# A decoder layer on one core: the loop body written three times, each with another order of the same calls

## The diff under test

The one loop becomes three, over j from -6 to 4, from 5 to 9, and from 10 to 15, on all five engines. Each body calls what the iterations in it need, once each, in an order of its own; SyncE's iteration 9 has an order of its own too. WARM, the rings and all functions that are called stay as they are. After the loops a few calls change places as well. Of TensorE, the head of each body, then GpSimd and SyncE, cut to their core:

```diff
@@ TensorE
-        for j in range(-6, NB):
-            turn_s(t[0])
-            turn_s(t[1])
-            warm(bb, "turn_x2")
...
-            turn_attn(bb)
-            up(t[0])
-            turn_x3(d - 1)
-            turn_s(t[2])
-            turn_s(t[3])
-            project(bb)
-            up(t[1])
-            turn_max(a)
-            route(c)
-            turn_x(l)
-            max_scores(a + 1, 0)
-            down(t[0])
-            rank(c)
-            up(t[2])
-            turn_p(d, 0)
-            down(t[1])
-            warm(bb, "turn_p")
-            turn_x2(bb)
-            turn_p(d, 1)
-            down(t[2])
-            warm(bb, "rank")
-            turn_p(d, 2)
-            turn_p(d, 3)
-            cross_scores(bb, 0)
...
+        for j in range(-6, 5):
+            key_side(n)          # first unit of the iteration
+            value_side(n)
+            turn_attn(bb)
+            turn_x3(d - 1)
+            project(bb)
+            turn_max(a)
+            route(c)
+            turn_x(l)
+            key_side(n)          # second unit
+            value_side(n)
+            rank(c)
+            max_scores(a + 1, 0)
+            warm(bb, "turn_p")
+            turn_p(d, 0)
+            turn_x2(bb)
+            warm(bb, "rank")
+            turn_p(d, 1)
+            turn_p(d, 2)
+            cross_scores(bb, 0)
+            turn_p(d, 3)
+            qk(l)
+            key_scores(a, 0)
+            key_scores(a, 1)
...
+        for j in range(5, 10):
+            turn_attn(bb)
+            turn_x3(d - 1)
+            warm(bb, "turn_x2")
+            turn_max(a)
+            project(bb)
+            route(c)
+            turn_x(l)
+            max_scores(a + 1, 0)
+            rank(c)
+            turn_p(d, 0)
+            warm(bb, "turn_p")
+            turn_x2(bb)
+            turn_p(d, 1)
+            turn_p(d, 2)
+            turn_p(d, 3)
+            cross_scores(bb, 0)
...
+        for j in range(10, NB):
+            turn_s(t[0])
+            turn_s(t[1])
+            turn_attn(bb)
+            up(t[0])
+            turn_s(t[2])
+            turn_x3(d - 1)
+            up(t[1])
+            project(bb)
+            turn_max(a)
+            route(c)
+            up(t[2])
+            turn_x(l)
+            down(t[0])
+            rank(c)
+            turn_p(d, 0)
+            down(t[1])
+            turn_x2(bb)
+            max_scores(a + 1, 0)
+            turn_p(d, 1)
+            max_scores(a + 1, 1)
+            turn_p(d, 2)
+            down(t[2])
+            key_scores(a, 0)
+            turn_p(d, 3)
+            cross_scores(bb, 0)
...
@@ GpSimd, iterations 5 to 9
-            rest_a(bb)
-            mask_keep(bb)
-            weigh_p(d, 0)
-            root_b(bb, 0)
-            weigh_p(d, 1)
-            scatter(c)
-            weigh_experts(c)
-            sub_max(d + 1, 0)
-            split_rest(l)
-            name_tokens(c + 2)
-            root_a(l + 1)
-            sub_max(d + 1, 1)
-            add_bo(bb)
-            root_b(d, 1)
-            split_w1(e)
+            rest_a(bb)
+            mask_keep(bb)
+            weigh_p(d, 0)
+            root_b(bb, 0)
+            weigh_p(d, 1)
+            add_bo(bb)
+            scatter(c)
+            sub_max(d + 1, 0)
+            name_tokens(c + 2)
+            split_rest(l)
+            root_a(l + 1)
+            weigh_experts(c)
+            sub_max(d + 1, 1)
+            root_b(d, 1)
+            split_w1(e)
@@ SyncE, iterations 5 to 8
-            load_w1(e)
-            load_x(l + 1)
-            load_keys(bb + 1)
-            store_parts(l)
-            store_w1(e)
-            load_stacks(l)
-            load_values(d + 1)
+            load_w1(e)
+            load_x(l + 1)
+            load_keys(bb + 1)
+            store_parts(l)
+            load_stacks(l)
+            store_w1(e)
+            load_values(d + 1)
```

More of the change, by code:

```diff
@@ L657, in tensor_program @@
                 value_side(n)
-            if j == -4:
-                fold(0, fxk, fxq)
-                fold(1, fxk, fxq)
             turn_attn(bb)
-            up(t[0])
             turn_x3(d - 1)
-            if j == -4:
-                vectors()
-            turn_s(t[2])
-            turn_s(t[3])
             if j == -2:
@@ L672, in tensor_program @@
             project(bb)
-            up(t[1])
             turn_max(a)
+            if j == -4:
+                fold(0, fxk, fxq)
+                fold(1, fxk, fxq)
+            if j == -4:
+                vectors()
             route(c)
@@ L679, in tensor_program @@
                 value_side(n)
+            rank(c)
             max_scores(a + 1, 0)
-            down(t[0])
+            warm(bb, "turn_p")
[10 more added lines that the diff above has]
+            max_scores(a + 1, 1)
+            cross_scores(bb, 1)
+            max_scores(a + 1, 2)
+            cross_out(d)
+            key_scores(a, 2)
+            max_scores(a + 1, 3)
+            times_v(a, 0)
+            times_v(a, 1)
+            key_scores(a, 3)
+            key_scores(a, 4)
+            times_v(a, 2)
+            key_scores(a, 5)
+            times_v(a, 3)
+            key_scores(a, 6)
+            times_v(a, 4)
+            key_scores(a, 7)
+            times_v(a, 5)
+            max_scores(a + 1, 4)
+            times_v(a, 6)
+            max_scores(a + 1, 5)
+            values(a + 1)
+            times_v(a, 7)
+            max_scores(a + 1, 6)
+            turn_o(bb + 1)
+            if j == -4:
+                fold(2, fxv, fxo)
+                fold(3, fxv, fxo)
+                value_bias()
+            max_scores(a + 1, 7)
+        for j in range(5, 10):
+            l, a, bb, d, c = j + 4, j + 2, j + 1, j, j - 1
+            t = [tile_at(j, k) for k in range(5)]
+            turn_attn(bb)
[6 more added lines that the diff above has]
+            max_scores(a + 1, 0)
             rank(c)
-            up(t[2])
             turn_p(d, 0)
-            down(t[1])
             warm(bb, "turn_p")
@@ L700, in tensor_program @@
             key_scores(a, 2)
-            turn_s(t[4])
             cross_out(d)
             max_scores(a + 1, 3)
+            key_scores(a, 3)
             times_v(a, 0)
-            up(t[3])
-            key_scores(a, 3)
             times_v(a, 1)
-            down(t[3])
             key_scores(a, 4)
@@ L714, in tensor_program @@
             times_v(a, 4)
-            up(t[4])
             key_scores(a, 7)
+            max_scores(a + 1, 4)
             times_v(a, 5)
-            max_scores(a + 1, 4)
+            max_scores(a + 1, 5)
             times_v(a, 6)
-            max_scores(a + 1, 5)
             times_v(a, 7)
@@ L724, in tensor_program @@
             turn_o(bb + 1)
[L725 to L728, removed]
             max_scores(a + 1, 7)
-            down(t[4])
+        for j in range(10, NB):
+            l, a, bb, d, c = j + 4, j + 2, j + 1, j, j - 1
+            t = [tile_at(j, k) for k in range(5)]
+            turn_s(t[0])
[17 more added lines that the diff above has]
+            turn_p(d, 1)
+            max_scores(a + 1, 1)
+            turn_p(d, 2)
[3 more added lines that the diff above has]
+            cross_scores(bb, 0)
+            key_scores(a, 1)
+            qk(l)
+            cross_scores(bb, 1)
+            key_scores(a, 2)
+            max_scores(a + 1, 2)
+            cross_out(d)
+            max_scores(a + 1, 3)
+            times_v(a, 0)
+            key_scores(a, 3)
+            times_v(a, 1)
+            key_scores(a, 4)
+            times_v(a, 2)
+            key_scores(a, 5)
+            times_v(a, 3)
+            key_scores(a, 6)
+            times_v(a, 4)
+            key_scores(a, 7)
+            max_scores(a + 1, 4)
+            times_v(a, 5)
+            max_scores(a + 1, 5)
+            times_v(a, 6)
+            times_v(a, 7)
+            max_scores(a + 1, 6)
+            values(a + 1)
+            turn_o(bb + 1)
+            max_scores(a + 1, 7)
         f = [tile_at(NB, k) for k in range(BESIDE[NB])]
@@ L734, in tensor_program @@
         up(f[0])
+        up(f[1])
         turn_x3(NB - 1)
         route(NB - 1)
-        up(f[1])
         turn_s(f[2])
@@ L922, in weigh_second @@
             last.then_inc(sem["weighed_1"], 1)
-        for j in range(-6, NB):
+        for j in range(-6, 5):
             l, a, bb, d, c = j + 4, j + 2, j + 1, j, j - 1
             t = [tile_at(j, k) for k in range(5)]
-            if j == -2:
-                for n in range(4):
-                    key_keep(n)
             exp_a(a - 1, 7)
@@ L933, in scalar_program @@
             keep_v(a)
-            keep_s(t[0])
+            if j == -2:
+                for n in range(4):
+                    key_keep(n)
             apply_x3(d - 1)
-            keep_s(t[1])
             for n in UNITS.get(j, ())[0:1]:
@@ L940, in scalar_program @@
             keep_x3t(d - 1)
-            keep_s(t[2])
-            gelu(t[0])
             apply_a(l)
             keep_max(a)
-            keep_s(t[3])
```

(275 more changed lines are left out.)

## The computation

```python
x = x + attn(layernorm(x), W_q, W_k, W_v, W_out)        # 16 heads of 8
x = x + xattn(layernorm(x), ctx, ctx, mask, Wq, bq, Wk, bk, Wv, bv, Wo, bo)   # 16 heads of 64, 64 keys, masked
x = x + ffn(layernorm(x), w_router, w1, b1, w2, b2)     # top 2 of 8 experts, 128 -> 512 -> 128, gelu
```

## Baseline

| | |
|---|---|
| median of 3 runs | 762.36 us (757.57 to 762.79) |
| the profiled execution | 761.09 us, span 759.1 us, mean TensorE clock 0.917 |
| TensorE matmul busy | 630.1 us (83%) |
| VectorE busy | 538.6 us (71%) |
| GpSimd busy | 472.7 us (62%) |
| ScalarE busy | 407.5 us (54%) |
| chain that ended last | TensorE 47%, VectorE 21%, issue 8%, GpSimd 7%, DMA 6%, ScalarE 6% |

### Profiler output for the unedited kernel

How to read it: one execution, slowest core, us unless ns; L and a number is a source line. 1 busy time by engine, 2 the same in 40 slices (tenths; PEclk the granted TensorE clock), 3 DMA queues, 4 the chain that set the end, 5 groups by cost and what they waited for, 6 DMA issues and landing times.

```text
span 759.1 us, 15584 instructions
## 1 busy us (share of the span) xinstructions
PE 630.1 (83%) x5411; PEld 460.9 (61%) x5411; DVE 538.6 (71%) x1197; ACT 407.5 (54%) x751; POOL 472.7 (62%) x618
## 2 busy tenths in 40 slices
PE   3485979999999998897988979898998888899940
PEld 2462426575765756465564648575756677899940
DVE  8474577888878887877878866868677463666528
ACT  1115555656576564554745574766566633455524
POOL 1110252767768687786876845767677777676655
PEclk9676889999999998899989999999999998999975
DMA  4456557586784964726436475747324395498328
GB/s 170 91 122 223 123 154 175 159 216 141 209 199 139 224 153 107 185 64 162 102 96 151 144 193 157 178 153 184 104 78 155 122 305 169 148 316 294 100 81 268
DMA packets 103918, 123.61 MB, mean 163 GB/s; under 512 B 10102, under 2 KB 79870, under 8 KB 103841
## 3 DMA queue, kind: packets, MB, share of 16 engines
q1 hardware_dynamic: 98432, 113.76, 54.1%
q0 software_dynamic: 4544, 8.47, 3.3%
q10 hardware_dynamic: 864, 0.39, 0.2%
HBM read 74.76 MB, written 48.35 MB: 162 GB/s over the span
## 4 chain that ended last, share of the span: by engine, by line
PE 47%; DVE 21%; issue 8%; POOL 7%; DMA 6%; ACT 6%; SPq 3%; ACTq 0%; DVEq 0%; POOLq 0%
PE small L645 9%; DVE max_a L1130 7%; PE small L577 6%; PE sums L496 6%; PE big L342 3%; DMA k_stack<-parts_dram 3%; PE big L482 3%; PE big L344 3%; PE big L343 3%; DVE fold_w L1378 2%; PE small L563 2%; DVE buffer L1201 2%; PE big L458 2%; POOL buffer L1571 1%; ACT key_or_y L760 1%
## 5 line engine op out<-in xcount | busy, mean ns | idle before, releaser
L1130 DVE TENSOR_REDUCE max_a<-big 128x4 f32<-128x1024 f32 x100 | 119.2, 1218 | 52.1 <-PE big L458 52.1
L851 ACT ACTIVATE probs<-big 128x1024 f32<-128x1024 f32 x112 | 108.5, 1031 | 63.8 <-PE big L482 63.6
L1579 POOL TENSOR_TENSOR buffer<-buffer,rec_b 128x1024 f32<-128x1024 f32 x32 | 60.9, 1905 | 65.7 <-DVE rec_b L1221 65.7
L1616 POOL DMA_INDIRECT xs_dram<-xn,slots x64 | 64.9, 1015 | 50.0 <-DVE slots L1290 35.4
L496 PE MATMUL sums<-probs,v_cols 128*32 128x256 f32 x1024 | 84.9, 405 | 3.4 <-DVE max_a L1130 3.1
L1571 POOL TENSOR_TENSOR buffer<-buffer,max_b 128x1024 f32<-128x1024 f32 x32 | 61.0, 1905 | 29.4 <-DVE max_b L1205 29.2
L577 PE MATMUL small<-buffer 128*128 128x128 f32 x512 | 62.9, 282 | 0.9 <-DVE buffer L1230 0.9
L577 PEld LDWEIGHTS small<-buffer 128*128 128x128 f32 x512 | 60.1, 196 | 4.1 <-issue 4.0
L645 PE MATMUL small<-setup_or_hidden 128*128 128x128 f32 x432 | 55.6, 283 | 3.0 <-ACT setup_or_hidden L913 1.1
L645 PEld LDWEIGHTS small<-setup_or_hidden 128*128 128x128 f32 x432 | 51.9, 197 | 5.9 <-ACT setup_or_hidden L913 3.4
L458 PE MATMUL big<-k_stack,q_stack 48*128 48x256 bf16 x400 | 41.4, 287 | 13.6 <-DMA k_stack<-parts_dram 11.1
(11 more groups left out here) (280 smaller groups left out, 1792.7 us busy)
## 6 DMA issues: line engine op xcount, KB each, us to landing
fold_gh<-w_dram SPq DMA_DIRECT2D x18, 512.0 KB
setup_or_hidden<-w SPq DMA_DIRECT2D x27, 322.0 KB
buffer<-a_all SPq DMA_DIRECT2D x16, 512.0 KB, 6.1
buffer<-u_all SPq DMA_DIRECT2D x16, 512.0 KB, 6.6
u_all<-buffer SPq DMA_DIRECT2D x30, 256.0 KB, 3.8
parts_dram<-parts SPq DMA_DIRECT2D x32, 192.0 KB, 2.4
q_stack<-parts_dram SPq DMA_DIRECT2D x32, 192.0 KB, 4.9
k_stack<-parts_dram SPq DMA_DIRECT2D x32, 192.0 KB, 5.6
```

What stands on the lines that cost most here:

```text
L851: eng.activation(probs[u % NPROB][:, :, :].rearrange("p h s -> p (h s)"), big.at("key", b, u)[:, :], ACT.Exp, scale=SCALE_A).then_inc(sem[ ...
L1130: eng.tensor_reduce(max_a[:, m, h0:h0 + 4].rearrange("p (a half) -> p half a", half=2), big.at("max", b, u)[:, :].rearrange("p (half a t) ...
L1579: eng.tensor_tensor(s_b[:, m, :, :], s_b[:, m, :, :], rec_b[:, m, :].unsqueeze(2).to_broadcast([P, NX, T2]), ALU.mult).then_inc(sem["p_b"], 1)
L1616: eng.indirect_dma_start(xs_dram, bass.IndirectOffsetOnAxis(ap=slots[:, b, at:at + 1], axis=0), xn3[b % 2][:, m, :], None, bounds_check=NE ...
```

## Measured

Change in run time: +2.9%.

| | before | after |
|---|---|---|
| median of 5 runs | 762.36 us | 782.78 us |
| ratio, 95% interval | | 1.0288 (1.0253 to 1.0324) |
| the profiled execution's span | 759.1 us | 783.2 us |
| mean TensorE clock of that execution | 0.917 | 0.907 |

The kernel became 2.9% slower by the ratio on record; the two medians alone give 2.7%. From the page of the kernel after: busy time and instructions by engine, the slices of TensorE and VectorE, and TensorE's clock.

The account below looks back on a forecast made before the run. The prediction took TensorE to bound the loop and summed 762.4 - 1 (early) - 3 (stacks) - 4 (filler) - 2 (clock) - 3 (from the tenth iteration) to about 749 us, between 734 and 768.

Parts of the forecast that it names:

- idle time, filler and clock: Whole loop: with no call removed, all gains were summed over TensorE's idle time, filler matmuls in the way, and its clock.
- Early iterations: Early iterations, TensorE idle 1.7 us in 40, some 8 us over all: 1 us gained.
- the late stacks: Middle iterations, TensorE waits 3.9 us for k_stack: 3 us gained by putting a store behind the stack loads.
- filler moved into a wait: Middle iterations: eight turn_x2 filler matmuls move from ahead of turn_attn to right before turn_max; 4 us of at most 8.5.
- the clock: Middle iterations: clock may rise with less idle; 14 us in full for 0.9 to 1.0, 2 us taken.
- From the tenth iteration on: Late iterations, 20 us of TensorE idle: 3 us gained with tile work at the head of each sequence.
- The sum, 749 us: Whole kernel: 762.4 us less 1, 3, 4, 2 and 3; faster by over 1% with chance 0.59.
- the rest: The ending, tiles alone and the combination, keeps its work: 0 us.
- The other side: Early order broken: two 1 us waits in each of ten iterations, clock 1.00 to 0.90, about 772 us; slower chance 0.16.

## Afterwards

### Why the prediction was wrong

The kernel took 782.78 us where 749 were forecast. The main cause is an overlap of two engines that the prediction did not consider: in the early and late iterations VectorE now finishes the cross-attention sums (`invert_sums`) before it splits the maxima (`split_max`). That releases a 1.90 us multiplication on GpSimd (`weigh_p`) just ahead of VectorE's small instructions on SBUF. One of them stands still until GpSimd's instruction ends, 1.90 us in place of 0.19, in each of five early iterations, and two of them in each of four late ones. TensorE waits for their result: 27.6 us in all, where it was 5.6. With the two calls put back on VectorE the changed kernel took 753.49 us (ratio 0.9923 to the kernel before). With the order kept and the GpSimd instruction made to wait for the end of the split it took 751.57 us (0.9894). With the two calls swapped alone in the kernel before, in the same iterations, that took 778.72 us (1.0272).

The Trainium skill, page "SBUF — State Buffer", section "SBUF: two separate sides", says that VectorE and GpSimd share one port pair as an exclusive lock: whichever starts first has it for its whole instruction, and the other is blocked. By that page a VectorE operation takes it if it runs in a mode with two ports, or if it has two SBUF inputs and the GpSimd operation reads SBUF, as `weigh_p` does. For `weigh_p` the traces agree. Nine times in the changed kernel the instruction with two SBUF inputs began inside `weigh_p`, and each time it ended 0.05 us after it, having taken 1.83 to 1.90 us.

Point by point:

- **TensorE bounds the loop, so idle time, filler and clock are the whole sum.** TensorE is still the busiest engine, at 82% of the span. The sum over these three terms is the step that failed: it has no term for instructions of other engines that become longer, and the new order on VectorE was not read against what it lets GpSimd start. VectorE's busy time grew by 23 us with no instruction added, and TensorE's wait for the split maxima by 22 us.
- **Early iterations: 1 us gained.** Measured 14.1 us lost, from ScalarE's copy of the turned maxima in iteration 0 to that in iteration 5. With the overlap taken away by putting the two calls back, this stretch still took 168.0 us against 161.7 before, at the same clock of 1.00, and with GpSimd made to wait 166.9 us. Its two largest waits of TensorE were 3.5 us for the copy of the attention sums and 3.3 us for a buffer of the ring `big` that the cross scores leave; neither was among its waits there before. So the new early order is itself 5 to 6 us slower there; which of its calls does it was not tried.
- **Middle iterations: 3 us from the late stacks, 4 us from filler moved into a wait, 2 us from the clock.** Measured 3.6 us gained in all, 127.7 to 124.1 us. TensorE's busy time fell by 3.2 us with the clock at 0.93 in place of 0.91, so the clock term was, if anything, too small. Its idle time fell by only 0.4 us, 15.6 to 15.2, where 7 us were counted for stacks and filler. The wait for the stacks, 3.9 us before, is gone. But the wait for the split maxima stayed at 5.6 us although filler now stands ahead of it, and waits of 3.1 us for `rank` and 2.5 us for `turn_attn` appeared. Which of the two terms failed is not separated. One reading behind them was wrong as well: the weight split stood at the end of GpSimd's sequence before the change too, and only its store was moved.
- **From the tenth iteration on: 3 us gained.** Measured 13.6 us lost between the same copies of iterations 9 and 13. With the two calls put back the stretch took 147.9 us against 154.1, so the new order gains 6.2 us there, and the overlap hid it. Of the 6.2 us, 3.2 are idle time of TensorE (16.5 to 13.4), which is what the term was about, and 3.0 are busy time, at a clock of 0.98 for 0.96.
- **The sum, 749 us.** Without the overlap 753.5 and 751.6 us were measured, 6 and 8 us less than the 759.6 of the kernel before beside them, where 13 were forecast. The direction of what was counted is right. That it comes within some 5 us of the forecast is luck in part. With the two calls put back, the profiled execution is 10.6 us shorter than that of the kernel before: 3.9 us gained up to iteration 0, where the prediction saw nothing apart, 6.3 lost to iteration 5, 3.5 gained to iteration 9, 6.2 gained to iteration 13, and 3.3 gained in the rest, for which it had 0. The step that was left out is worth 28 us (1.0288 / 0.9923 = 1.037, of 753.5 us) and decides the sign.
- **The other side: new waits of 1 us in ten iterations, and the early clock down to 0.90, 772 us.** That is the side on which it ended, but by another mechanism. The waits come from the overlap and not from the early order; they lie in nine iterations, 1.5 us each early and 3.3 us late, and the early clock fell only to 0.97.

How 21 us of longer VectorE instructions (561.8 against 540.5 us busy) become some 30 us: between the profiled executions of the changed kernel and of the one in which GpSimd waits, the span differs by 31.7 us. TensorE's wait on the split maxima differs by 20.6 us (27.6 against 7.0). TensorE's busy time for the same matmuls differs by 14.5 us (639.5 against 625.0), with a mean granted clock of 0.907 against 0.926. The remaining -3.4 us are left to the other waits, which were not followed. That the longer idle stretches cost the clock is inferred from these numbers; the clock was not varied by itself.

### What to carry to other kernels

When the order of calls changes on VectorE or GpSimd, look at what each call releases on the other one: a long GpSimd instruction with two SBUF inputs that starts just ahead of short VectorE instructions on the critical path holds one of them for what is left of it. Put the critical ones first, or let GpSimd wait for them; in this kernel an added wait made the program some 30 us faster. The sign in a profile is a group whose instruction count is unchanged while its longest duration jumps (0.19 to 1.90 us here), with the end of a GpSimd instruction at the same moment; the view of TensorE's waits names only VectorE, the engine that was held. The sign stood already in the trace of the kernel before, in a harmless place. An operation on 2 elements took 0.21 us there, and 0.74 and 0.90 us the two times that it began inside a 2.37 us subtraction of GpSimd on 1,024 elements:

```profile
L1354 DVE SCALAR_TENSOR_TENSOR places<-fold_gh,expert_f x27: 206/213/898, 442.5 to 723.3; 128x2 uint32<-128x2 f32 x27
```

### What the runs showed of the hardware

- The hold lasts for what is left of one GpSimd instruction, not of a series: with two `weigh_p` back to back (3.76 us), one VectorE instruction got through between them, and the next stood still again.
- VectorE instructions with one SBUF input stood still too where they were a plain scalar operation or a cast: 1.76 us for 0.17, and 1.81 us for 0.18.
- Other VectorE instructions were not held while GpSimd worked. The reduction of 1,024 PSUM elements kept its range of 1.21 to 1.23 us over all 128 executions, the batch statistics on SBUF took 0.27 to 0.30 us, and the sum of a PSUM tile and an SBUF tile 0.42 us.
- Not every GpSimd instruction on SBUF held VectorE. In the kernel before, an operation with two SBUF inputs of 2 elements began twice inside GpSimd's 0.7 us scalar operation on 128 elements, with 0.3 us of it left, and kept its 0.21 us. As far as GpSimd's spans can be read that closely, the rule quoted above did not hold there, and the measurement decides; the reason stays open. Inside the 2.37 us subtraction on 1,024 elements the same operation took 0.74 and 0.90 us.
- Who starts first is not held: `weigh_p` began ahead of the held instruction each time and took 1.90 us with and without the overlap. It happens the other way round too. Near the start of the changed kernel GpSimd's operation on 2 elements took 1.00 us in place of 0.19; it began inside a 1.18 us operation of VectorE on SBUF and ended 0.05 us after it:

```profile
8.12 1.18 DVE L1199 TENSOR_TENSOR fold_w<-fold_w 128x1016 f32<-128x1016 f32 x1
8.36 1.00 POOL L1705 TENSOR_TENSOR rstd_a<-moments_a,eps_col 128x2 f32<-128x2 f32 x1 [2.66 <-DVE moments_a L1247]
```
